# A graph-attention megakernel: the tail of the score stage rearranged, and its last store left in flight across the barrier

## The edit

Four things are altered in the stage's tail.

- Products are made and copied two PSUM banks at a time: four banks (0 to 3) in place of two (3 and 7), one copy of 128 x 1024 in place of two of 128 x 512.
- The squares are taken during the score evictions (third part), q's by ScalarE and k's by VectorE, and are bf16, as `hsel` is; their eight matmuls run in one go ahead of the first edge tile. The casts of `Wcf` and of the edge features move to the fourth part of the scores.
- The maxima, the root and the broadcast of `top` come earlier in each stream, and use bank 7 in place of bank 2.
- `ec` is one buffer for both stages, and the wait for its stores moves from the end of the first stage to the first reuse of each half in the second. To make room, other buffers change places.

```diff
-            sp.wait_ge(s_ecout, Q * (k + 1))
+            sp.wait_ge(s_ecout, 2 * (k + 1))
             sp.dma_start(ec_dram[:, Q * k:Q * (k + 1)], ec[:, k % 2]).then_inc(st["s_ec"][k % 2], 16)
-        for s_ec in st["s_ec"]:
-            sp.wait_ge(s_ec, 16 * (EARLY // Q) // 2)
-        sp.wait_ge(st["s_blank"], 16)
...
     def _(dve):
...
+            if n == 2 and h == 1:
+                dve.wait_ge(s_qk_out[0], CT)
+                dve.wait_ge(s_qk_out[1], CT)
+                for c in range(CT):
+                    dve.tensor_tensor(squares[:, 1, c, :], kT[:, c, :], kT[:, c, :], ALU.mult).then_inc(s_sq[1], 1)
...
+        for k in range(EARLY // Z):
+            dve.wait_ge(s_hi, k + 1)
+            dve.tensor_tensor(ea_hl[:, k, :, 1, :], ea[:, Z * k:Z * (k + 1), :], ea_hl[:, k, :, 0, :].bitcast(F32),
+                              ALU.subtract).then_inc(s_lo, 1)
...
-            if t == EARLY - Q - 1:
+            if t == R - 1:
                 for k in range(2):
-                    dve.wait_ge(s_nmm, 4 * (k + 1))
+                    dve.wait_ge(s_nmm, k + 1)
                     dve.tensor_reduce(most[:, k:k + 1], ps[0:H0, k, :], AX.X, ALU.max).then_inc(s_most, 1)
...
     def _(act):
...
+            if n == 2 and h == 0:
+                act.wait_ge(s_qk_out[0], CT)
+                act.wait_ge(s_qk_out[1], CT)
+                for c in range(CT):
+                    act.activation(squares[:, 0, c, :], qT[:, c, :], ACT.Square).then_inc(s_sq[0], 1)
+            if n == 3 and h == 0:
+                act.wait_ge(s_wc, 32)
+                act.activation(Wch[:], Wcf[:], ACT.Copy).then_inc(s_wch, 1)
+                act.wait_ge(s_ea, 16)
+                for k in range(EARLY // Z):
+                    act.activation(ea_hl[:, k, :, 0, :], ea[:, Z * k:Z * (k + 1), :], ACT.Copy).then_inc(s_hi, 1)
...
-            for t in range(Q * k, Q * (k + 1)):
-                act.wait_ge(s_ecmm, t + 1)
-                act.activation(ec[:, k % 2, t % Q, :], ps[:, (3, 7)[t % 2], :], ACT.Copy).then_inc(s_ecout, 1)
+            for u in range(2):
+                act.wait_ge(s_ecmm, 2 * k + u + 1)
+                act.activation(ec[:, k % 2, 2 * u:2 * u + 2, :], ps[:, 2 - 2 * u:4 - 2 * u, :], ACT.Copy).then_inc(s_ecout, 1)
...
     def _(pe):
...
         pe.wait_ge(s_hsel, 1 + H0)
+        for k in range(2):
+            pe.wait_ge(s_sq[k], CT)
+            product(pe, ps[0:H0, k, :], [(hsel[:, c, :], squares[:, k, c, :]) for c in range(CT)]).then_inc(s_nmm, 1)
...
-            for i in range(CT * k, CT * (k + 1)) if k < 2 else ():
-                pe.wait_ge(s_sq, i + 1)
-                pe.matmul(ps[0:H0, i // CT, :], hsel[:, i % CT, :], squares[:, i % 2, :], start=(i % CT == 0),
-                          stop=(i % CT == CT - 1)).then_inc(s_nmm, 1)
...
 # attention_edges
-    ec = cx.sb("ec", [P, 2, Q, C], F32, tmp)
+    ec = st["ec"]
...
-            if k >= k0 + 2:
-                act.wait_ge(st["s_ec"][k % 2], 16 * (k // 2))
+            act.wait_ge(st["s_ec"][k % 2], 16 * (k // 2))
```

More of the change, by code:

```diff
@@ L209, in attention_scores @@
         z = cx.sb("z0", [P, NT, C], F32, first)
-        parts = cx.sb("parts0", [P, 8 * C], F32R, first)
         v = cx.sb("v", [P, NT, C], F32, first)
-    ec = cx.sb("ec0", [P, 2, Q, C], F32, tmp)
+        bv = cx.sb("bv_b", [P, C], F32, first)
+        bias = cx.sb("bias", [P, ET, H0], F32, first)
+        blank = cx.sb("blank", [P, ST, ROW], F32, first)
+        iota_i = cx.sb("iota_i", [P, N], I32, first)
+    parts, ec = st["parts0"], st["ec"]
     ea_hl = cx.sb("ea_hl0", [P, 2, Z, 2, EA], F32R, tmp)
@@ L222, in attention_scores @@
     stage = cx.wB[:].rearrange("p (a n h) -> p a n h", a=2, h=H0)
-    bv = cx.sb("bv_b", [P, C], F32, tmp)
     cols = cx.sb("cols0", [P, 4, CT], F32, tmp)
-    bias = cx.sb("bias", [P, ET, H0], F32, tmp)
-    blank = cx.sb("blank", [P, ST, ROW], F32, tmp)
-    iota_i = cx.sb("iota_i", [P, N], I32, tmp)
     norm = Norm(cx, "n0", tmp)
     order = Order(cx, "so", tmp)
-    hsel = cx.sb("hsel", [P, CT, H0], F32, tmp)
-    squares = cx.sb("squares", [P, 2, N], F32, tmp)
+    hsel = cx.sb("hsel", [P, CT, H0], BF16, tmp)
+    squares = cx.sb("squares", [P, 2, CT, N], BF16, tmp)
     bmax = cx.sb("bmax", [P, H0], F32, tmp)
     most = cx.sb("most", [H0, 6], F32, tmp)
-    s_hsel, s_bmax, s_sq, s_nmm, s_most, s_root, s_bT, s_gb = (
-        cx.sem("s0_" + n) for n in ("hsel", "bmax", "sq", "nmm", "most", "root", "bT", "gb"))
+    s_sq = [cx.sem("s0_sq_act"), cx.sem("s0_sq_dve")]
+    s_hsel, s_bmax, s_nmm, s_most, s_root, s_bT, s_gb = (
+        cx.sem("s0_" + n) for n in ("hsel", "bmax", "nmm", "most", "root", "bT", "gb"))
     rows_in, row_i = st["rows_in"], st["row_i"]
@@ L271, in _ @@
         sp.wait_ge(st["s_vout"], 16)
+        sp.wait_ge(st["s_blank"], 16)
         for k in range(2):
@@ L362, in _ @@
             dve.tensor_scalar(oh_f[:, t % R, :], cx.iota_h[:], cx.dst_f[:, t:t + 1], None, ALU.is_equal).then_inc(s_ohf, 1)
[L363 to L366, removed]
-            if t == EARLY - Q - 1:
+            if t == R - 1:
                 for k in range(2):
-                    dve.wait_ge(s_nmm, 4 * (k + 1))
+                    dve.wait_ge(s_nmm, k + 1)
                     dve.tensor_reduce(most[:, k:k + 1], ps[0:H0, k, :], AX.X, ALU.max).then_inc(s_most, 1)
                 dve.wait_ge(s_bT, 1)
-                dve.tensor_reduce(most[:, 2:3], ps[0:H0, 2, 0:P], AX.X, ALU.max).then_inc(s_most, 1)
+                dve.tensor_reduce(most[:, 2:3], ps[0:H0, 7, 0:P], AX.X, ALU.max).then_inc(s_most, 1)
                 dve.wait_ge(s_most, 3)
                 dve.tensor_tensor(most[:, 3:4], most[:, 0:1], most[:, 1:2], ALU.mult).then_inc(s_most, 1)
-        dve.wait_ge(s_root, 1)
-        dve.scalar_tensor_tensor(out=most[:, 5:6], in0=most[:, 4:5], scalar=0.125, in1=most[:, 2:3],
-                                 op0=ALU.mult, op1=ALU.add).then_inc(s_most, 1)
+            if t == 3 * Q - 1:
+                dve.wait_ge(s_root, 1)
+                dve.scalar_tensor_tensor(out=most[:, 5:6], in0=most[:, 4:5], scalar=0.125, in1=most[:, 2:3],
+                                         op0=ALU.mult, op1=ALU.add).then_inc(s_most, 1)
         rows_s = st["rows_s"]
@@ L389, in _ @@
         dve.wait_ge(s_gb, 1)
-        dve.tensor_copy(st["top"][:], ps[:, 2, P:P + H0])
+        dve.tensor_copy(st["top"][:], ps[:, 7, P:P + H0])
     @block.scalar
@@ L426, in _ @@
             act.activation(stage[:, n % 2, :, h], ps[:, u % 8, :], ACT.Copy, scale=0.125).then_inc(s_ev[0], 1)
[L427 to L433, removed]
         def products_out(k):
@@ L449, in _ @@
             if k >= 2:
-                act.wait_ge(s_ecmm, Q * (k - 1))
+                act.wait_ge(s_ecmm, 2 * (k - 1))
             act.activation(eaT[:, k % 2], ps[:, 5 + k % 2, :], ACT.Copy).then_inc(s_eaT, 1)
@@ L453, in _ @@
                 products_out(k - 1)
[L454 to L457, removed]
+            if k == 1:
                 act.wait_ge(s_most, 4)
@@ L484, in _ @@
         pe.wait_ge(s_bmax, 1)
-        pe.transpose(ps[0:H0, 2, 0:P], bmax[:], cx.ident[:]).then_inc(s_bT, 1)
+        pe.transpose(ps[0:H0, 7, 0:P], bmax[:], cx.ident[:]).then_inc(s_bT, 1)
         pe.wait_ge(s_hsel, 1 + H0)
+        for k in range(2):
+            pe.wait_ge(s_sq[k], CT)
+            product(pe, ps[0:H0, k, :], [(hsel[:, c, :], squares[:, k, c, :]) for c in range(CT)]).then_inc(s_nmm, 1)
         pe.matmul(ps[:, 4, :], cx.zero_r[:, 0:P], cx.zero_r[:], start=True, stop=False)
@@ L493, in feature_products @@
             for u in range(Q):
-                t = Q * k + u
-                if t >= 2:
-                    pe.wait_ge(s_ecout, t - 1)
+                if k == 0 and u == 2:
+                    pe.wait_ge(s_most, 2)
+                if k >= 1 and u % 2 == 0:
+                    pe.wait_ge(s_ecout, 2 * (k - 1) + u // 2 + 1)
                 edges = eaT[:, k % 2, u * P:(u + 1) * P]
-                product(pe, ps[:, (3, 7)[t % 2], :], [(edges, Wch[:]), (edges, Wcl[:])]).then_inc(s_ecmm, 1)
+                m = product(pe, ps[:, (2 + u) % 4, :], [(edges, Wch[:]), (edges, Wcl[:])])
+                if u % 2 == 1:
+                    m.then_inc(s_ecmm, 1)
         for k in range(EARLY // Q):
@@ L505, in _ @@
                     pe.wait_ge(s_lo, t // Z + 1)
-                part = ea_hl[:, t // Z % 2, t % Z].rearrange("p k f -> p (k f)")
+                part = ea_hl[:, t // Z, t % Z].rearrange("p k f -> p (k f)")
                 m = pe.transpose(ps[:, 5 + k % 2, t % Q * P:(t % Q + 1) * P], part.bitcast(F32), cx.ident[:])
@@ L513, in _ @@
                 feature_products(k - 1)
-            for i in range(CT * k, CT * (k + 1)) if k < 2 else ():
-                pe.wait_ge(s_sq, i + 1)
-                pe.matmul(ps[0:H0, i // CT, :], hsel[:, i % CT, :], squares[:, i % 2, :], start=(i % CT == 0),
-                          stop=(i % CT == CT - 1)).then_inc(s_nmm, 1)
+        pe.wait_ge(s_most, 5)
```

(8 more changed lines are left out.)

## The program it belongs to

```python
# layer 0: sparse attention, L = C = 512, H = 8 heads, D = 64, E = 8192 edges (row = src, col = dst)
q = (z @ Wq + bq).reshape(L, H, D)
k = (z @ Wk + bk).reshape(L, H, D)
v = (z @ Wv + bv).reshape(L, H, D)
scores = jnp.einsum('ehd,ehd->eh', q[row], k[col]) * scale + bias
m = jax.ops.segment_max(scores, row, num_segments=L)
p = jnp.exp(scores - m[row])
...
# layer 2: mean of the edge features over the edges of a node
summed = jax.ops.segment_sum(edge_attr, col, num_segments=x.shape[0])
...
# layer 3: edge MLP, whose input holds 64 edge features beside two node rows
edge_feat = jnp.concatenate([x[src], x[dst], edge_attr], axis=-1)
h = mish(edge_feat @ W1 + b1)
```

## Where the time went without the edit

| quantity | value |
|---|---|
| time, median of 3 runs | 1175.71 us (1173.62 to 1179.41) |
| the profiled execution's own time | 1174.24 us |
| its span in the profile | 1172.2 us |
| mean granted TensorE clock | 0.923 |
| TensorE busy | 965.2 us (82%) |
| VectorE busy | 757.5 us (65%) |
| ScalarE busy | 632.6 us (54%) |
| GpSimd busy | 438.9 us (37%) |

### One profiled run, no edit

The page is one execution under the profiler, slowest core; times in us unless marked ns, Lnnn a source line. Parts: engine busy times, 40 slices in busy tenths (PEclk is TensorE's granted clock), DMA queues, the critical chain, the costliest instruction groups (busy, mean ns, idle before and its releaser), DMA issues. The chain is left out here.

```text
span 1172.2 us, 12901 instructions
## 1 busy us (share of the span) xinstructions
PE 965.2 (82%) x4332; PEld 741.6 (63%) x4332; DVE 757.5 (65%) x1469; ACT 632.6 (54%) x832; POOL 438.9 (37%) x360
## 2 busy tenths in 40 slices
PE   2968778599777977989778796879999999999953
PEld 2733256455456766867766585667877877887742
DVE  6562775365455559647965445657887787788656
ACT  2465257211025435645652352578898889888551
POOL 5772677677500000000000000575765766663020
PEclk8998899699988978999899797979999999999987
DMA  6174427866530060010003304698978877883010
GB/s 214 40 282 162 159 58 263 297 185 193 144 90 1 1 251 1 1 37 0 2 15 138 99 1 161 140 173 208 161 151 154 152 142 141 159 157 56 0 27 36
DMA packets 60847, 136.27 MB, mean 116 GB/s; under 512 B 17280, under 2 KB 17280, under 8 KB 58112
## 3 DMA queue, kind: packets, MB, share of 16 engines
q0 software_dynamic: 28320, 52.54, 24.2%
q1 hardware_dynamic: 29840, 77.89, 18.8%
q10 hardware_dynamic: 2640, 5.24, 1.3%
HBM read 105.60 MB, written 30.05 MB: 116 GB/s over the span
## 5 line engine op out<-in xcount | busy, mean ns | idle before, releaser
L1659 POOL DMA_INDIRECT wB<-xa_dram,src_i x64 | 115.0, 1796 | 512.1 <-DMA xa_dram<-xab 428.7
L186 PE MATMUL ps<-parts 128*128 128x512 f32 x792 | 199.3, 414 | 41.9 <-DVE parts L173 40.5
L186 PEld LDWEIGHTS ps<-parts 128*128 128x128 f32 x792 | 157.9, 202 | 82.7 <-DVE parts L173 25.9
L1820 PE MATMUL ps<-oh,m_hl 128*128 128x512 f32 x512 | 124.8, 396 | 1.1 <-DVE m_hl L1734 1.1
L1668 POOL DMA_INDIRECT wB<-xb_dram,dst_i x64 | 105.4, 1646 | 20.9 <-issue 19.2
L1820 PEld LDWEIGHTS ps<-oh,m_hl 128*128 128x128 f32 x512 | 94.0, 188 | 20.4 <-DVE m_hl L1734 2.0
L143 PE MATMUL ps<-W2h,hh 128*128 128x512 f32 x256 | 101.7, 397 | 2.6 <-DVE hl L1723 2.6
L143 PE MATMUL ps<-W2l,hh 128*128 128x512 f32 x256 | 101.2, 395 | 0.0
L143 PE MATMUL ps<-W2h,hl 128*128 128x512 f32 x256 | 101.1, 395 | 0.0
L603 POOL DMA_INDIRECT s<-s_dram,pair_i x70 | 71.2, 1017 | 46.9 <-POOLq L69 25.9
L853 PE MATMUL ps<-xT,local_f 128*128 128x512 f32 x140 | 78.2, 649 | 7.2 <-DVE xT L688 6.3
(11 more groups left out here) (350 smaller groups left out, 2047.5 us busy)
## 6 DMA issues: line engine op xcount, KB each, us to landing
ec_dram<-ec SPq DMA_DIRECT2D x16, 1024.0 KB, 4.1
wB<-ec_dram SPq DMA_DIRECT2D x32, 512.0 KB, 6.4
s_dram<-wB SPq DMA_DIRECT2D x4, 2048.0 KB, 7.5
wB<-in_L_gnn_W_dram SPq DMA_DIRECT2D x4, 2048.0 KB, 12.1
wA<-in_L_gnn_W_dram SPq DMA_DIRECT2D x2, 2048.0 KB, 10.5
wB<-in_L_gnn_W_dram SPq DMA_DIRECT2D x1, 4096.0 KB, 14.9
wA<-in_L_gnn_W_dram SPq DMA_DIRECT2D x3, 1024.0 KB, 11.8
wA<-in_L_gnn_Wfc_dram SPq DMA_DIRECT2D x1, 2048.0 KB, 20.6
```

Source lines behind the costliest of these rows:

```text
L186: m = pe.matmul(self.ps[:, bank + n, :], a[:, i % 2, 0, cols], b[:, i % 2, 1, :], start=first and j == 0, stop=last and j == 2)
L1659: pool.indirect_dma_start(g[:, k % G, u, :], None, st["xa_dram"], Offset(ap=cx.src_i[:, B * k + u:B * k + u + 1], axis=0), compute_op=ALU. ...
L1820: m = pe.matmul(ps[:, 4 + c, :], a[:, 1 - r, u, c * P:(c + 1) * P], oh[:, 1 - r, u, :], start=False, stop=False)
```

## A guess before measuring

No single engine was taken as full in the tail; small hand-offs between ScalarE, TensorE and VectorE set it. About 11 us from an earlier last copy and 4.1 us of store landing sum to 15 us: 1161 us, range 1155 to 1168.

## On the chip

The kernel now needs 1.4% less time.

The changed kernel took 1158.41 us (median of 4 runs, 1156.07 to 1162.06) against 1175.84 us before, measured beside it: a ratio of 0.9862, with an interval of [0.9832, 0.9891]. In a second comparison, on another occasion, it took 1160.31 us against 1174.80 us: 0.9885 [0.9863, 0.9906]. The change makes the kernel 14 to 17 us faster.

A forecast was written before the change was run, and what follows sets the result against it.

The forecast's parts named there:

- The squares: Stage's tail: 9.0 us of matmuls and hand-offs removed, 2 to 3 us added in bf16; last copy about 11 us earlier.
- The copies: Copies of products in the tail: two banks at once save little; a group of four tiles keeps its 3.3 us.
- The store's landing: End of the stage: the last products store's landing, 4.1 us, leaves the path to the barrier.
- The floor: Sorted rows' load, issued at about 99 us, lands near the last copy's time; costs at most 1 or 2 us.
- The gain should pass to the end: Stages after the tail: barriers separate them, so the gain, summed as 15 us, should reach the kernel's end.
- strongest way to a slower kernel: Later stages: granted TensorE clock falls 2 to 3 hundredths, some 24 us, about 1184 us; chance of slower by over 0.5%: 0.03.

## Review

### Why the prediction was right, and where a step missed

**The main cause, first.** The kernel got faster because the stage's tail, from the end of the last score eviction to the first gather of the next stage, fell from 37.4 to 21.8 us, and all stages behind it start that much earlier. The parts were put in one after another. With the squares' part alone (squares in bf16, taken during the score evictions, their matmuls ahead of the edge tiles, and the casts and maxima earlier) the tail was 26.9 us, 10.6 us less than before. The two-bank copies brought it to 25.7 us, 1.1 us less, and the store left in flight to 21.8 us, 4.0 us less. The three fill the 15.7 us by the way they are counted; in the other order the store makes 3.6 us and the copies 1.6 us.

**The squares.** The forecast took 9.0 us of matmuls and the hand-offs off the path, moved some 4.5 us of ScalarE's work into its waits, added 2 to 3 us for bf16 matmuls in one run, and had the last copy of products about 11 us earlier. Measured: 12.2 us (31.5 us became 19.3 us from the last score eviction to the end of the last copy). The squares and casts did go into time that ScalarE spent waiting for score stores: 6.7 us of waiting became 3.0 us. TensorE's rows of the kernel before, then of the changed kernel:

```profile
86.76 0.48 PE L507 MATMUL ps<-ident,ea_hl 128*128 128x128 f32 x1 [1.32 <-DVE ea_hl L365]
...
90.36 5.33 PE L516 MATMUL ps<-squares,hsel 128*8 128x512 f32 x8 [0.78 <-ACT squares L433]
95.62 0.33 PE L507 MATMUL ps<-ident,ea_hl 128*128 128x128 f32 x1
...
100.79 3.63 PE L516 MATMUL ps<-squares,hsel 128*8 128x512 f32 x8 [1.21 <-ACT squares L433]
104.35 0.33 PE L507 MATMUL ps<-ident,ea_hl 128*128 128x128 f32 x1
```

```profile
85.65 3.39 PE L143 MATMUL ps<-squares,hsel 128*8 128x512 bf16 x8
...
89.31 0.27 PE L513 MATMUL ps<-ident,ea_hl 128*128 128x128 f32 x1
```

TensorE had ended the work before each stretch at 89.59 and 99.58 us, so the two stretches held the edge tiles up for 6.0 and 4.8 us, waits included (95.62 - 89.59 and 104.35 - 99.58). The bf16 matmuls took 3.39 us, a little more than estimated, but held up the first edge tile by only 1.8 us: it began 4.06 us after the last eviction, in place of 2.23 us behind the casts and VectorE's residual. That makes 9.0 us of the 12.2. Most of the rest has two sources that the forecast put at nothing: the copies (below), and the clock, since the first four edge tiles ran at a granted clock of 0.50 before (2.8 us) and of 1.00 after (1.5 us). And the forecast does not add up its 11 us: its 9.0 us, 2.0 us of waits in its row and 1.8 us of casts, less 2.5 us, make 10.3 us. So the mechanism was right, and that the sum came so near is in part luck.

What the forecast did not separate is that neither half of this does it alone: bf16 at the old places shortened the tail by 2.5 us, while the changed kernel with f32 squares kept a tail of 27.5 us, 5.7 us more than in bf16. One half leaves the matmuls waiting for ScalarE's squares between the edge tiles, the other puts 8.7 us of f32 matmuls ahead of them all. In bf16 the move is worth 8.1 us (35.0 to 26.9 us of tail); in f32 it is worth some 4.8 us, an estimate: 37.4 - 27.5, less the 5.1 us of the copies and the store. No run moves the casts, the maxima or VectorE's half of the squares by themselves.

In the changed kernel those matmuls ran at 3.39 / 8 = 424 ns each, with a granted clock of 0.53 in the window from 85.6 to 88.9 us, so nearly all of it at the lower level, 1.2 GHz. The Trainium skill, in "TensorE: Matmul & The Clock Gate", section "Wait — 56ns, not 53.3ns?", gives 426.7 ns from start to start for 512 columns at that level; the trace agrees.

With f32 squares at the same place the eight took 8.73 us at a granted clock of 0.80: 8.73 x 0.80 x 2400 / 8 = 2095 cycles each, about four times 512. The Trainium skill, in "FP8 and Floating Point Precision", section "TensorE Precision Notes", says that true FP32 takes four passes through the array; the trace agrees, and shows them as two entries a matmul.

**The copies.** The forecast kept the pace of a group of four tiles and so gave two-bank copies nothing, and they brought 1.1 to 1.6 us of tail. It read the wrong rows: it took 114.96 - 111.67 = 3.3 us as the pace before, and the second of these belongs to the last group, with no edge copy in it. The pace between full groups was 111.67 - 107.86 = 3.8 us, by this row of the kernel before, and two banks at a time brought it to 3.3 us.

```profile
107.86 1.09 ACT L440 ACTIVATE ec<-ps 128x512 f32<-128x512 f32 x2 [0.33 <-PE ps L143]
```

In all traces the copies of the last group wait for the store of the second group to land, 0.94 us in the changed kernel, since `ec` has two halves; the forecast did not see that wait.

**The store's landing.** The forecast took 4.1 us, the median landing, off the path. With the wait for the store put back alone, the tail grew by 4.0 us and the kernel took 1164.5 us. Between the kernel before and the changed one, the time from the end of the last copy to the first gather fell by 3.5 us (5.9 to 2.4 us): 12.2 and 3.5 make the 15.7 us.

**The floor.** The load of the sorted rows, which VectorE works on before the stage ends, was forecast to cost at most 1 or 2 us. It cost nothing: it landed 3.9 us after its issue, and VectorE was done at 104.37 us, 0.2 us before the last copy ended. But its issue at 99.55 us no longer followed the second store: SyncE's queue waited 0.8 us (1.5 us in the second trace) for GpSimd's last scatter to land. A little more taken from the copies would meet that.

**The gain should pass to the end.** This is the step that missed in part, with no harm to the sum. In both profiled executions of the changed kernel, the stages behind `attention_edges` (the stage of the gathers) took 5.4 to 5.5 us longer than before (854.1 and 854.0 us from their first DMA to the end of the span, in place of 848.6), though their instructions are the same. `attention_edges` itself took 199.6 and 203.0 us from its first DMA to that of the next stage, and 202.3 us before. So the first trace adds up as 0.7 us more ahead of the tail, 15.7 less in it, 2.7 less in the edge stage and 5.5 more behind it, which makes the 12.2 us between the spans.

The edge stage is the less certain part. Over the eight traces it took 198.1 to 203.2 us: 198.1, 198.4, 199.1 and 202.3 us in the four kernels that wait for the store, and 199.6, 200.7, 203.0 and 203.2 us in the four traces with the store in flight. One kernel alone spans 3.4 us, so it is not shown whether the store in flight costs this stage anything. The forecast's strongest way to a slower kernel was a granted clock lower by 2 to 3 hundredths in later stages, worth 24 us (on top of 1161 us that is 1185, not the 1184 it gives). This is its small form: in the two graph-attention stages together the clock was 0.91 in place of 0.93, and they took 4 us more, while the clock of the whole span was 0.921 and 0.922 against 0.923. The medians, 17.4 and 14.5 us below before, show that it did not eat the gain.

### What to carry to other kernels

Where engines hand small pieces to each other, look for the work that sits between the pieces and for an idle gap to move it to; but move it in a form that is cheap where it lands, since eight f32 matmuls put ahead of everything took 8.7 us, as long as between the pieces. A stage's last store need not be waited for at its end if its buffer can live on; wait where the buffer is used again. And compare such a change by a stretch of the trace whose work changed, not by the span: here the stretch repeated to 0.05 us, the time to some 3 us.

### What the runs showed of the hardware that was not expected

Two stages with the same 800 matmuls took, in seven of eight traces, one of two times, with the granted clock. The windows go from the first DMA of the first graph-attention stage to the first DMA behind the second one (columns: length, busy time and count of PE, PEld, DVE, ACT, POOL, then the granted clock, the DMA share and GB/s), in turn for the kernel before, the changed kernel (198.7 us at 0.91 in its second trace as well), and the changed kernel with f32 squares:

```profile
417.40:612.00 194.60, 162.90 (x800) 139.59 (x800) 134.03 (x387) 102.49 (x179) 0.00 (x0) 0.93 0.12 44
```

```profile
400.50:599.10 198.60, 165.70 (x800) 141.64 (x800) 134.18 (x387) 102.34 (x179) 0.00 (x0) 0.91 0.13 43
```

```profile
409.40:604.10 194.70, 161.71 (x800) 138.44 (x800) 133.99 (x387) 102.47 (x179) 0.00 (x0) 0.94 0.13 44
```

Counts and busy times of VectorE and ScalarE agree; what differs is TensorE's clock and busy time. Finer windows follow. The first three lie 30 to 40 us into the first of the two stages, where TensorE is half idle, for the kernel before, the changed kernel and the one with f32 squares. The last two are the first 10 us of the second stage, for the kernel before and the changed one:

```profile
447.40:457.40 10.00, 5.43 (x32) 4.97 (x32) 9.76 (x44) 4.52 (x6) 0.00 (x0) 0.83 0.00 1
```

```profile
430.50:440.50 10.00, 6.56 (x35) 6.40 (x35) 9.76 (x46) 3.04 (x4) 0.00 (x0) 0.66 0.01 2
```

```profile
439.40:449.40 10.00, 4.14 (x33) 3.72 (x32) 9.76 (x44) 4.52 (x6) 0.00 (x0) 1.00 0.01 2
```

```profile
505.40:515.40 10.00, 8.01 (x29) 6.55 (x30) 4.14 (x8) 4.24 (x8) 0.00 (x0) 0.83 0.32 106
```

```profile
490.10:500.10 10.00, 7.96 (x22) 6.31 (x23) 3.90 (x7) 3.35 (x6) 0.00 (x0) 0.66 0.41 106
```

In these traces a low clock costs more in one place than in another. In the first place the kernel before had 0.83 of the clock and the f32 one 1.00, and the first stage took both 88.0 and 88.1 us; there VectorE is busy for 9.76 of the 10 us. In the second place TensorE did 22 matmuls at 0.66 of the clock where it did 29 at 0.83 in the same time, before and with f32 squares. In all, the changed kernel lost 1.6 us in the first stage (89.6 us) and 2.4 us in the second.

With only the squares' part, and with only the wait for the store put back, the two stages showed the slower time too (198.8 and 198.6 us), with squares in bf16 at their old places the faster one (194.7 us), and with the copies put back one between (196.4 us). Why an execution gets one or the other was not tested: it does not follow whether the squares were moved, as the kernel with f32 squares at the new places shows the faster time, and one or two profiles of each kernel are too few to say how often each comes. The profiled executions of the changed kernel were the slowest of their four in both sets (1162.06 and 1165.13 us), so the other executions may have had less of it. The Trainium skill, in "TensorE: Matmul & The Clock Gate", section "What's actually happening", says that the same kernel can show different numbers of matmuls at the lower clock from run to run; these traces agree that equal work is clocked differently, and no run here shows the cause.
